# First attention of a five-stage tower: each head's scores from its own 51 partitions instead of 128 half-zero ones

## The chip, the cores and the metric

The kernel runs on the 8 NeuronCores of one Trainium2 chip. Every core takes 2 of the 16 images and runs the same program with no exchange between cores. The metric is the device time of the slowest core, in microseconds (us). About 2% is what a measurement of this kernel tells from no change.

## The reference

A tower of five stages on tokens of 64 channels, 1024 tokens an image: embedding, causal attention with 8 heads of 8 channels, mixture of experts, full attention with 4 heads of 16 channels, and a sliced attention. The change touches the first attention alone:

```python
q = q.reshape(Bq, Tq, H, HD).transpose(0, 2, 1, 3)      # H = 8, HD = 8, Tq = 1024 here
att = jnp.einsum('bhqd,bhkd->bhqk', q, k) * (1.0 / math.sqrt(HD))
att = jnp.where(causal[None, None], att, jnp.float32(-jnp.inf))
att = jax.nn.softmax(att, axis=-1)
y = jnp.einsum('bhqk,bhkd->bhqd', att, v)
```

## The kernel before

Queries and keys are split into three bf16 parts each, and the products that matter are laid out as a longer contraction: a head has `R = 6 * hd + 3` rows, 51 in the first attention and 99 in the second. The last 3 rows carry the row maximum of the scores (against rows of ones on the other side), so that a score comes out with its maximum already subtracted. These rows go through a tensor in DRAM (`attn_stack`) and come back into `attn_qs` and `attn_ks`.

With 51 rows, two heads share the 128 partitions (`PACK = 2`): the even head has partitions 0 to 50, the odd head 64 to 114. `attn_qs` holds such pairs. `attn_ks` holds one block of columns for every head, 8 in all, of which only the partitions of that head are filled; the rest is zero. A score is then a matmul over all 128 partitions (`K = P`), in which the other head's queries meet zeros. The zeros come from four memsets on GpSimd at the start, and SyncE waits for them (`s_zero`) before the first read of the stack. With 99 rows, in the second attention, `PACK` is 1 and nothing is shared.

An attention does three things on TensorE (PE), in an order fixed by a table (`AttentionPlan`) and by `tower_order()`:

- **maxima** (`maximum`, L607): queries by keys for one head and 128 queries, up to 512 keys wide, into one of three PSUM banks. VectorE (DVE) reduces each to a row maximum (L739) and so frees the bank. 192 of these in the first attention;
- **scores** (`score`, L645): keys by queries, up to 512 queries wide, into one of three other banks. ScalarE (ACT) takes the exponential (L552). 192 again;
- **products** (`products`, L631): probabilities by values in f32, four heads side by side in 32 columns each.

Where a block crosses the causal diagonal, a further matmul follows at once on the same bank: it adds the mask, 128 columns wide, with the 128 by 128 identity as weights (L610 behind a maximum, L648 behind a score). Of the 384 maxima and scores of the first attention, 256 have a mask matmul behind them. In a step, two scores are issued, a maximum or more, a score, a maximum, the products of the step before, and a last score.

Heads come in fours (`GH = 4`, index `j`), so that neighbours in `j` lie on different partition halves. Other small matmuls named below: L616 turns the maxima, L716 the outputs, L670 makes queries and keys of the next image; L509 to L512 split them on DVE or POOL (GpSimd); L448 and L449 are SyncE's reads of the stack into `attn_qs` and `attn_ks`; L171 to L179 prepare the experts' weights. L1348, L1365, L1373 and L1441 belong to the last stage and are named only because their operands lie on 64 partitions or stand next to such ones.

Of the kernel before, what the change touches and what calls it, by code (L numbers as in the profile page):

```python
# [18 lines left out]
F32 = mybir.dt.float32  # L19
BF16 = mybir.dt.bfloat16  # L20
# [355 lines left out]
def attention_phase(nc, ctx, mem, banks, misc, norm, H, name, plan, item, io, h_ready, earlier, banks_free):  # L376
# [41 lines left out]

    s_const, s_fill, s_zero = sem("const"), sem("fill"), sem("zero")
    bias_added, v_set = sem("bias_added"), sem("v_set")  # L420
# [16 lines left out]
    def sync(sp):  # L437
        def fetch(b, half):

            wait_stored(sp, b, half)  # L440
            if b == 0 and half == 0:
                sp.wait_ge(s_fill, 32 * NB)
                if PACK == 2:
                    sp.wait_ge(s_zero, 4)
            for a in range(PACK):
                q_rows = stack[b, half, 0].rearrange("r (t a) x -> a r t x", a=PACK)[a]
                k_rows = stack[b, half, 1].rearrange("r (t a) x -> a r t x", a=PACK)[a]
                sp.dma_start(qs[b][64 * a:64 * a + R, half], q_rows).then_inc(stack_read[b][half], 16)  # L448
                sp.dma_start(ks[b][64 * a:64 * a + R, half, 0:heads].rearrange("p (t a) x -> p t a x", a=PACK)[:, :, a],  # L449
                             k_rows).then_inc(stack_read[b][half], 16)  # L450

# [62 lines left out]
    def gpsimd(pool):  # L514
        def step(what, b, arg):
            if what == "ln" and 4 in arg[1]:
                norm.pool_ln(pool, item + b, arg[0])
            elif what == "stack" and POOL_STORES and b == 0:
                store(pool, b, arg, 1, keys_written[arg])
            elif what == "parts" and arg[1] == "pool":  # L520
                split_qk(pool, b, arg[0])
            elif what == "consts":
                if PACK == 2:

                    for i in range(2):
                        pool.memset(qs[i][:].bitcast(F32), 0.0).then_inc(s_zero, 1)
                        pool.memset(ks[i][:].bitcast(F32), 0.0).then_inc(s_zero, 1)
        return step
# [60 lines left out]
    def tensor(pe):  # L589
        K = P if PACK == 2 else R  # L590
        fetched = []

        def maximum(k, m):
# [9 lines left out]
            for half in (qt // QT, kh):  # L603
                if (b, half) not in fetched:
                    pe.wait_ge(stack_read[b][half], 16 * 2 * PACK)
                    fetched.append((b, half))
            r = pe.matmul(out[:, 0:w], qs[b][0:K, qt // QT, hh // PACK, P * (qt % QT):P * (qt % QT) + P],  # L607
                          ks[b][0:K, kh, hh, 0:w], start=True, stop=not diag)
            if diag:
# [26 lines left out]
        def score(g, j):  # L636

            k, kt = plan.at[g]
            b, h0, qh = units[k]
            q0, w, diag = width(g)  # L640
            n = GH * g + j
            if n >= SCORES:
                pe.wait_ge(exp_done, n + 1 - SCORES)
            into = scores_t[:, n % SCORES, 0:w]
            r = pe.matmul(into, ks[b][0:K, kt // 4, h0 + j, P * (kt % 4):P * (kt % 4) + P],  # L645
                          qs[b][0:K, qh, (h0 + j) // PACK, q0 - 512 * qh:512], start=True, stop=not diag)
            if diag:
                r = pe.matmul(into[:, 0:P], identb[:], mask[:, 1, :], start=False, stop=True)  # L648
            r.then_inc(st_ready, 1)
# [1037 lines left out]
def vit_tower_kernel(nc, io, out):  # L1687
    with ExitStack() as ctx:
# [68 lines left out]
        with ExitStack() as scope:  # L1757
            attn["probs"] = sb("attn_probs", [P, 2 * 4, 512], scope=scope)
            attn["qs"] = [sb(f"attn_qs{i}", [P, 2, 4, T // 2], BF16, scope) for i in range(2)]
            attn["ks"] = [sb(f"attn_ks{i}", [P, 2, 8, T // 2], BF16, scope) for i in range(2)]  # L1760
        late = ("wt", "rn", "sa", "at", "zz", "ot", "res")
# [179 lines left out]
```

## Time and profile before

| what | value |
|---|---|
| time, median of 3 runs | 581.98 us (581.77 to 596.88) |
| profiled execution, span of the slowest core (core 6) | 587.5 us |
| profiled execution, spans of the eight cores | 570.7 to 587.5 us |
| PE busy | 479.1 us (82%), 2819 instructions |
| PE weight loads | 198.0 us, beside the matmuls |
| DVE busy | 367.6 us (63%) |
| ACT busy | 274.2 us (47%) |
| POOL busy | 138.4 us (24%) |

The profile gives the span of an execution, from its first to its last instruction; no other time of the profiled execution is at hand, and its span of 587.5 us is already 5.5 us above the median of the runs. The first attention is the stretch from 58 to 230 us of that span. A busy PE is not one at its peak: matmuls overlap, so what one costs in a dense stream is the distance from its start to the next start.

### The profile page before, as it was taken

Reading aid. Unit: us, or ns where it says so; the run is one execution under the profiler, and the core shown is the slowest. Engines: PE = TensorE matmul, PEld = TensorE weight load, DVE = VectorE, ACT = ScalarE, POOL = GpSimd, SP = SyncE. Lnnn points to the kernel's source line nnn. Section 1 sums busy time; section 2 is a strip of 40 time slices with the busy share of each in tenths; the row PEclk is TensorE's granted clock in tenths of the full one; section 3 lists DMA queues with packets and bytes.
Section 4 is the critical chain, followed back from the end, with each engine's and each line's share of the span. In section 5 each row is a group of like instructions: output and inputs, shape, how many; then the busy total and the mean of one; then the engine's idle time right before and its main releaser. Section 6 shows DMA issues by size and latency. Waiting matters only on the chain.

```text
span 587.5 us, 7778 instructions; the slowest of 8 cores (570.7 to 587.5 us)
## 1 busy us (share of the span) xinstructions
PE 479.1 (82%) x2819; PEld 198.0 (34%) x2856; DVE 367.6 (63%) x765; ACT 274.2 (47%) x541; POOL 138.4 (24%) x123
## 2 busy tenths in 40 slices
PE   7870789963999899879977997769899989758986
PEld 3340333421535433323322332232324322324443
DVE  3340899778778954065836789458877752577711
ACT  0130124640555679647543443325665688535421
POOL 7120000366000030054363223212013030264300
PEclk9785688875789999999987999788999899989999
DMA  7531140033200000000003300021340000000000
GB/s 211 169 107 66 58 149 3 11 92 88 64 2 2 3 1 2 0 2 2 1 13 97 74 37 0 3 51 58 66 100 1 1 1 1 2 0 1 1 19 19
DMA packets 19494, 23.13 MB, mean 39 GB/s; under 512 B 7113, under 2 KB 17193, under 8 KB 18816
## 3 DMA queue, kind: packets, MB, share of 16 engines
q1 hardware_dynamic: 19168, 21.85, 13.2%
q0 software_dynamic: 288, 0.79, 0.5%
q8 instruction: 23, 0.38, 0.3%
q14 instruction: 15, 0.12, 0.1%
HBM read 15.66 MB, written 7.11 MB: 39 GB/s over the span
## 4 chain that ended last, share of the span: by engine, by line
PE 46%; DVE 26%; ACT 7%; issue 7%; SPq 6%; DMA 5%; POOL 4%; another core or an unknown queue 0%; ACTq 0%; DVEq 0%; POOLq 0%
DVE attn_mxp L739 9%; PE banks L607 8%; PE banks L631 8%; PE banks L645 7%; PE banks L1014 3%; PE banks L963 3%; ACT attn_probs L552 3%; DMA attn_ks<-attn_stack 3%; SPq L497 2%; PE banks L1434 2%; PE banks L1344 1%; DMA tok_x<-tok_x_dram 1%; PE banks L670 1%; SPq L464 1%; POOL norm_stat L73 1%
## 5 line engine op out<-in xcount | busy, mean ns | idle before, releaser
L739 DVE TENSOR_REDUCE attn_mxp<-banks 128x1 f32<-128x512 f32 (+3 forms) x320 | 178.6, 605 | 54.2 <-PE banks L610 30.2
L552 ACT ACTIVATE attn_probs<-banks 128x512 f32<-128x512 f32 (+3 forms) x320 | 151.8, 537 | 113.6 <-PE banks L648 64.4
L607 PE MATMUL banks<-attn_ks,attn_qs 99*128 99x512 bf16 (+4 forms) x311 | 111.3, 384 | 48.3 <-DMA attn_ks<-attn_stack 28.0
L645 PE MATMUL banks<-attn_qs,attn_ks 99*128 99x512 bf16 (+4 forms) x311 | 102.5, 374 | 10.4 <-ACT attn_probs L552 4.7
L631 PE MATMUL banks<-attn_probs,attn_v 128*32 128x512 f32 (+3 forms) x640 | 80.7, 578 | 1.2 <-ACT attn_ot L543 0.6
L607 PEld LDWEIGHTS banks<-attn_ks,attn_qs 128*128 128x128 bf16 (+1 forms) x320 | 31.9, 102 | 128.0 <-DVE attn_mxp L739 76.0
L944 ACT ACTIVATE moe_hs<-banks,moe_b 128x512 f32<-128x512 f32 x64 | 43.9, 688 | 56.5 <-PE banks L1014 53.8
L897 POOL TENSOR_TENSOR moe_yt<-moe_yt,moe_yw 128x512 f32<-128x512 f32 x28 | 35.6, 1270 | 107.3 <-DVE moe_yw L1061 106.7
L73 POOL TENSOR_TENSOR norm_stat<-norm_stat,norm_mhalf 128x4 f32<-128x4 f32 x16 | 16.3, 1027 | 181.4 <-DVE norm_stat L67 181.3
L1014 PE MATMUL banks<-norm_xt,moe_w1p 128*128 128x512 bf16 x181 | 54.9, 411 | 1.9 <-ACT attn_ot L543 1.0
L645 PEld LDWEIGHTS banks<-attn_qs,attn_ks 128*128 128x128 bf16 (+1 forms) x320 | 31.5, 103 | 65.6 <-ACT attn_probs L552 44.7
L963 PE MATMUL banks<-moe_hs,moe_w 128*64 128x512 f32 x128 | 38.1, 677 | 5.6 <-ACT moe_hs L944 5.0
L610 PE MATMUL banks<-attn_mask,identb 128*128 128x128 bf16 x128 | 30.7, 249 | 0.5 <-DVE attn_mxp L739 0.3
L1014 PEld LDWEIGHTS banks<-norm_xt,moe_w1p 128*128 128x128 bf16 x192 | 18.4, 104 | 31.8 <-issue 8.6
L1061 DVE TENSOR_TENSOR moe_yw<-banks,moe_ws 128x512 f32<-128x512 f32 x28 | 19.0, 685 | 15.8 <-PE banks L963 15.7
L648 PE MATMUL banks<-attn_mask,identb 128*128 128x128 bf16 x128 | 28.1, 231 | 0.2
L1223 POOL TENSOR_TENSOR sl_wn<-sl_es,sl_rs 128x512 f32<-128x512 f32 x16 | 16.7, 1047 | 45.1 <-DVE sl_rs L1474 45.1
L1344 PE MATMUL banks<-sl_wn,norm_xn 128*65 128x512 f32 x32 | 17.6, 632 | 8.6 <-ACT sl_wt L1275 8.3
L1538 DVE TENSOR_REDUCE sl_mx<-banks 128x8 f32<-128x512 f32 x16 | 10.9, 678 | 19.3 <-PE banks L1457 19.2
L631 PEld LDWEIGHTS banks<-attn_probs,attn_v 128*32 128x32 f32 x640 | 13.0, 110 | 22.3 <-ACT attn_probs L552 11.0
L246 PE MATMUL banks<-tok_x,tok_mw 128*64 128x512 f32 x64 | 18.0, 713 | 2.8 <-DMA tok_x<-tok_x_dram 2.8
L1315 ACT ACTIVATE sl_es<-sl_ls 128x512 f32<-128x512 f32 x16 | 10.1, 630 | 21.1 <-DVE sl_ls L1540 18.0
(203 smaller groups left out, 589.9 us busy)
## 6 DMA issues: line engine op xcount, KB each, us to landing
attn_stack<-attn_parts SPq DMA_DIRECT2D x14, 192.0 KB, 2.8
tok_x<-tok_x_dram SPq DMA_DIRECT2D x2, 1152.0 KB, 8.5
tok_x<-tok_x_dram SPq DMA_DIRECT2D x2, 1024.0 KB, 11.2
attn_stack<-attn_parts SPq DMA_DIRECT2D x14, 128.0 KB, 2.8
attn_qs<-attn_stack SPq DMA_DIRECT2D x8, 204.0 KB
attn_ks<-attn_stack SPq DMA_DIRECT2D x8, 204.0 KB
attn_qs<-attn_stack SPq DMA_DIRECT2D x4, 396.0 KB
attn_ks<-attn_stack SPq DMA_DIRECT2D x4, 396.0 KB
```

What stands on the lines that cost most here:

```text
L552: act_e.activation(probs[:, GH * slot + j, 0:w], scores_t[:, n % SCORES, 0:w], ACT.Exp, scale=SCALE).then_inc(exp_done, 1)
L607: r = pe.matmul(out[:, 0:w], qs[b][0:K, qt // QT, hh // PACK, P * (qt % QT):P * (qt % QT) + P], ks[b][0:K, kh, hh, 0:w], start=True, stop= ...
L610: r = pe.matmul(out[:, w - P:w], identb[:], mask[:, 0, :], start=False, stop=True)
L631: r = pe.matmul(out_t[32 * j:32 * j + 32, q0 - 512 * qh:512], vv[b][:, kt, h0 + j, :], probs[:, GH * slot + j, 0:w], start=(kt == 0), stop ...
L645: r = pe.matmul(into, ks[b][0:K, kt // 4, h0 + j, P * (kt % 4):P * (kt % 4) + P], qs[b][0:K, qh, (h0 + j) // PACK, q0 - 512 * qh:512], sta ...
L648: r = pe.matmul(into[:, 0:P], identb[:], mask[:, 1, :], start=False, stop=True)
L739: dve.tensor_reduce(mxp[:, k % 4, j, qt % QT, kh:kh + 1], banks[:, plan.bank[n], 0:w], AX.X, ALU.max)\
L897: pool.tensor_tensor(yt[:, half, :], yt[:, half, :], yw[:, p % 2, :], ALU.add).then_inc(pair_added, 1)
L944: a.activation(hs[:, s % 4, :], zb[:, s % 2, :], ACT.Relu, bias=b1[:, s % E:s % E + 1])\
L963: r = pe.matmul(yb[64 * k:64 * k + 64, p % 2, :], w2[:, 2 * p % E + k, :], hs[:, (2 * p + k) % 4, :], start=True, stop=True, skip_group_ch ...
L1014: r = pe.matmul(zb[:, s % 2, :], w1p[w][:, e, :], x[b][:, 4 * half:4 * half + 4, :].rearrange("p t q -> p (t q)"), start=(k == 0), stop=(k ...
L1344: r = pe.matmul(xwp[0:C + 1, :], norm.xn[b][:, t, :], w, start=(t == 0), stop=(t == NT - 1))
```

## The change

The key tensor of the first attention shrinks from 8 to 4 blocks, packed as the query tensor is. A head's maxima and scores read only that head's 51 partitions, from partition 0 or from 64, on both sides. In the built program these 384 matmuls then carry a tile of 64 rows by 128 columns at row 0 or row 64 of the array, where they carried one of 128 by 128; the mask matmuls keep 128 by 128, the products 128 by 32. The four memsets and the wait for them go.

```diff
-            if b == 0 and half == 0:
-                sp.wait_ge(s_fill, 32 * NB)
-                if PACK == 2:
-                    sp.wait_ge(s_zero, 4)
...
-                sp.dma_start(ks[b][64 * a:64 * a + R, half, 0:heads].rearrange("p (t a) x -> p t a x", a=PACK)[:, :, a],
-                             k_rows).then_inc(stack_read[b][half], 16)
+                sp.dma_start(ks[b][64 * a:64 * a + R, half], k_rows).then_inc(stack_read[b][half], 16)
...
-            elif what == "consts":
-                if PACK == 2:
-                    for i in range(2):
-                        pool.memset(qs[i][:].bitcast(F32), 0.0).then_inc(s_zero, 1)
-                        pool.memset(ks[i][:].bitcast(F32), 0.0).then_inc(s_zero, 1)
...
-        K = P if PACK == 2 else R
+        def rows(hh):
+            return slice(64 * (hh % PACK), 64 * (hh % PACK) + R)
...
-            r = pe.matmul(out[:, 0:w], qs[b][0:K, qt // QT, hh // PACK, P * (qt % QT):P * (qt % QT) + P],
-                          ks[b][0:K, kh, hh, 0:w], start=True, stop=not diag)
+            r = pe.matmul(out[:, 0:w], qs[b][rows(hh), qt // QT, hh // PACK, P * (qt % QT):P * (qt % QT) + P],
+                          ks[b][rows(hh), kh, hh // PACK, 0:w], start=True, stop=not diag)
...
-            r = pe.matmul(into, ks[b][0:K, kt // 4, h0 + j, P * (kt % 4):P * (kt % 4) + P],
-                          qs[b][0:K, qh, (h0 + j) // PACK, q0 - 512 * qh:512], start=True, stop=not diag)
+            r = pe.matmul(into, ks[b][rows(hh), kt // 4, hh // PACK, P * (kt % 4):P * (kt % 4) + P],
+                          qs[b][rows(hh), qh, hh // PACK, q0 - 512 * qh:512], start=True, stop=not diag)
...
-            attn["ks"] = [sb(f"attn_ks{i}", [P, 2, 8, T // 2], BF16, scope) for i in range(2)]
+            attn["ks"] = [sb(f"attn_ks{i}", [P, 2, 4, T // 2], BF16, scope) for i in range(2)]
```

The `s_fill` wait itself stays. On PE no instruction moves. Its order in a dense stretch of the first attention (maxima with masks, a product, an unmasked score), before:

```order
234 L610 MATMUL banks<-attn_mask,identb 128x128
235 L607 MATMUL banks<-attn_ks,attn_qs 128x384
236 L610 MATMUL banks<-attn_mask,identb 128x128
237 L631 MATMUL banks<-attn_probs,attn_v 32x512 x4
238 L607 MATMUL banks<-attn_ks,attn_qs 128x384
239 L610 MATMUL banks<-attn_mask,identb 128x128
240 L645 MATMUL banks<-attn_qs,attn_ks 128x512
241 L607 MATMUL banks<-attn_ks,attn_qs 128x384
```

And the same place on PE after the change, where the line numbers are smaller because lines above went away (L601 is L607 of before, L604 is L610, L625 is L631, L640 is L645, L643 is L648):

```order
234 L604 MATMUL banks<-attn_mask,identb 128x128
235 L601 MATMUL banks<-attn_ks,attn_qs 128x384
236 L604 MATMUL banks<-attn_mask,identb 128x128
237 L625 MATMUL banks<-attn_probs,attn_v 32x512 x4
238 L601 MATMUL banks<-attn_ks,attn_qs 128x384
239 L604 MATMUL banks<-attn_mask,identb 128x128
240 L640 MATMUL banks<-attn_qs,attn_ks 128x512
241 L601 MATMUL banks<-attn_ks,attn_qs 128x384
```

Row for row the same: the size printed is that of the output, which did not change. What changed is that L601 and L640 now name a 64-row tile and their neighbours do not.

On POOL, the start of the program before:

```order
7 L104 MEMSET norm_xn 128x8 x2
8 L105 MEMSET norm_x 128x1024
9 L526 MEMSET attn_qs 128x2048
10 L527 MEMSET attn_ks 128x4096
11 L526 MEMSET attn_qs 128x2048
12 L527 MEMSET attn_ks 128x4096
13 L73 ISA
14 L73 TENSOR_TENSOR norm_stat<-norm_stat,norm_mhalf 128x4 x2
```

And after:

```order
7 L104 MEMSET norm_xn 128x8 x2
8 L105 MEMSET norm_x 128x1024
9 L73 ISA
10 L73 TENSOR_TENSOR norm_stat<-norm_stat,norm_mhalf 128x4 x2
11 L494 DMA attn_stack<-attn_parts 64x3x512
```

The four memsets are gone, and nothing else on POOL changed its place.

## Rows read from the trace of the kernel before

**Rows 1.** Spans and mean granted TensorE clock of the cores.
```profile
core 2: 570.7 us, clock 0.931
...
core 6: 587.5 us, clock 0.887
```

**Rows 2.** Chain of waits, 57 to 230 us: shares of that stretch by line.
```profile
by line: DVE attn_mxp L739 19.3%; PE banks L631 14.6%; PE banks L607 14.5%; PE banks L645 11.8%; DMA attn_ks<-attn_stack 6.4%; ACT attn_probs L552 5.2%; issue 4.0%; PE banks L610 3.8%; PE banks L648 2.5%; DVE moe_b2r L177 2.4%; DVE moe_b2r 
```

**Rows 3.** Stretches of the first attention: busy us of each engine, granted clock, DMA.
```profile
core 6: us, PE busy (x) PEld busy (x) DVE busy (x) ACT busy (x) POOL busy (x), PEclk, DMA share, GB/s
58.00:72.00 14.00, 11.09 (x65) 5.24 (x67) 12.16 (x34) 1.15 (x3) 0.00 (x0) 0.67 0.19 63
72.00:82.00 10.00, 7.65 (x30) 2.42 (x29) 10.00 (x22) 2.77 (x6) 0.00 (x0) 0.81 0.61 221
82.00:100.00 18.00, 16.73 (x117) 6.81 (x118) 16.77 (x40) 7.13 (x20) 0.00 (x0) 0.81 0.01 2
100.00:119.00 19.00, 17.59 (x120) 8.89 (x123) 13.80 (x33) 11.02 (x26) 5.45 (x5) 0.81 0.09 19
119.00:144.00 25.00, 9.56 (x56) 4.69 (x55) 21.54 (x25) 7.34 (x15) 19.52 (x9) 0.63 0.36 90
144.00:187.00 43.00, 42.57 (x309) 19.29 (x314) 31.69 (x75) 23.56 (x56) 0.00 (x0) 0.83 0.09 27
187.00:208.00 21.00, 19.36 (x168) 9.81 (x168) 19.26 (x47) 12.88 (x33) 1.99 (x2) 1.00 0.01 2
208.00:230.00 22.00, 20.03 (x174) 7.94 (x178) 10.17 (x31) 18.48 (x42) 3.35 (x3) 1.00 0.01 1
```

**Rows 4.** The same stretches, mask matmuls alone (first count: matmuls).
```profile
58.00:72.00 14.00, 8.34 (x32) 3.85 (x33) 0.67 0.19 63
72.00:82.00 10.00, 1.82 (x8) 0.74 (x7) 0.81 0.61 221
82.00:100.00 18.00, 7.24 (x33) 3.50 (x33) 0.81 0.01 2
100.00:119.00 19.00, 5.28 (x23) 2.57 (x24) 0.81 0.09 19
144.00:187.00 43.00, 17.81 (x80) 8.54 (x80) 0.83 0.09 27
187.00:208.00 21.00, 7.08 (x34) 3.32 (x34) 1.00 0.01 2
208.00:230.00 22.00, 4.11 (x20) 1.96 (x20) 1.00 0.01 1
```

**Rows 5.** PE in order of time: start, duration, matmuls at a change of tile.
```profile
205.84 0.33 PE L607 MATMUL banks<-attn_ks,attn_qs 128*128 128x384 bf16 x1
206.00 0.22 PE L610 MATMUL banks<-attn_mask,identb 128*128 128x128 bf16 x1
206.15 1.07 PE L631 MATMUL banks<-attn_probs,attn_v 128*32 128x512 f32 x8
...
453.43 0.48 PE L1373 MATMUL banks<-sl_wk,sl_wq 64*64 64x64 f32 x4 [0.78 <-DVE sl_wvo L1489]
453.84 0.61 PE L645 MATMUL banks<-attn_qs,attn_ks 99*128 99x512 bf16 x1
...
564.47 0.60 PE L1348 MATMUL banks<-ident,sl_wn 128*128 128x128 f32 x4
565.00 0.47 PE L1441 MATMUL banks<-ident,sl_ot 64*128 64x64 f32 x8
```

**Rows 6.** PE in order of time: one half of L1441 alone.
```profile
584.33 0.46 PE L1441 MATMUL banks<-ident,sl_ot 64*128 64x64 f32 x4 [0.29 <-ACT sl_ot L1307]
```

**Rows 7.** In order of time: SyncE's stack reads, and PE's two long waits.
```profile
43.22 3.51 SPq L448 DMA_DIRECT2D attn_qs<-attn_stack  x1
46.77 2.99 SPq L449 DMA_DIRECT2D attn_ks<-attn_stack  x1
...
57.97 0.26 PE L607 MATMUL banks<-attn_ks,attn_qs 128*128 128x128 bf16 x1 [15.29 <-DMA attn_ks<-attn_stack]
...
143.69 0.29 PE L607 MATMUL banks<-attn_ks,attn_qs 128*128 128x128 bf16 x1 [6.03 <-DVE attn_mxp L739]
```

More of the change, by code:

```diff
@@ L417, in attention_phase @@
     stack = nc.dram_tensor(f"{name}_stack", [NB, 2, 2, R, heads, T // 2], BF16, kind="Internal").ap()
-    s_const, s_fill, s_zero = sem("const"), sem("fill"), sem("zero")
+    s_const, s_fill = sem("const"), sem("fill")
     bias_added, v_set = sem("bias_added"), sem("v_set")
@@ L644, in score @@
             into = scores_t[:, n % SCORES, 0:w]
-            r = pe.matmul(into, ks[b][0:K, kt // 4, h0 + j, P * (kt % 4):P * (kt % 4) + P],
-                          qs[b][0:K, qh, (h0 + j) // PACK, q0 - 512 * qh:512], start=True, stop=not diag)
+            hh = h0 + j
+            r = pe.matmul(into, ks[b][rows(hh), kt // 4, hh // PACK, P * (kt % 4):P * (kt % 4) + P],
+                          qs[b][rows(hh), qh, hh // PACK, q0 - 512 * qh:512], start=True, stop=not diag)
             if diag:
```

## The prediction, made before the changed kernel ran

> **What bounds the kernel now.** I read the spans of the cores first. The slowest, core 6, takes 587.5 us at a mean granted clock of 0.887; core 2 takes 570.7 us at 0.931 [rows 1]. Then the chain of waits over the first attention, 57 to 230 us: the matmuls of maxima, scores, products and masks (L607, L645, L631, L610, L648) hold 47% of it and DVE's maximum L739 19% [rows 2]. Who waits for whom changes within this stretch, so I read the engines stretch by stretch [rows 3]. From 58 to 72 us and from 82 to 100 us PE and DVE are both nearly full and take turns. From 72 to 82 us DVE is busy for 10.00 of 10 us: DVE sets the time. From 100 to 119 us PE does, with 17.59 of 19 us. From 119 to 144 us PE is busy for 9.56 of 25 us; DVE and POOL are full. From 144 to 187 us PE is busy for 42.57 of 43 us. From 187 to 208 us PE and DVE are level, and from 208 to 230 us ACT's exponentials are nearly full at 18.48 of 22 us, with PE at 20.03.
>
> A matmul on this path is paid by the distance to the next start. L607 at 205.84 has 384 columns and L610 starts 0.16 us later, which is 384 columns at 2.4 GHz [rows 5]. Nothing in that depends on how many of the 128 rows do work.
>
> **What goes: the zero rows themselves.** Removing them saves nothing by itself, since a 51-row matmul streams as many columns as a 128-row one.
>
> **What goes: memsets, their wait, the spread layout of the keys.** The memsets are off the path. The first maximum waits 15.29 us for the keys' read, and the reads of the stack that end this wait are issued at 43.22 and 46.77 us [rows 7], behind the stores of the stack, which need the queries and keys computed; the memsets run at the very start of the program, on an engine with nothing to do between. I take 0. If the cover were gone, they would cost their own length. The keys' read now lands in one piece per partition, as the queries' read does already. That cost is not in the trace; its nearest rows are the two issues, 3.51 us for the queries and 2.99 us for the keys [rows 7], so the layout of the queries is 0.5 us dearer to issue or no different. I take 0, with 0.5 us either way. For the second image the same read is hidden: PE waits for DVE until 143.69 us, long after the keys are there.
>
> **What comes: changes of tile size.** PE issues its matmuls in the same order. But before, a score or maximum and the mask behind it had the same tile, 128 by 128; now it is 64 by 128, then 128 by 128, then 64 by 128 for the next head. What does such a change cost? In a stream of one tile size, a matmul starts 0.17 us before the end of the one ahead: L607 runs from 205.84 to 206.17 and L610 starts at 206.00. At a change of size it starts 0.07 us before that end: L610 ends at 206.22 and L631, with a 128 by 32 tile, starts at 206.15. Two rows show it with 64-row tiles. L1348 (128 by 128) ends at 565.07 and L1441 (64 by 128) starts at 565.00: 0.07. L1373 (64 by 64) ends at 453.91 and L645 (128 by 128) starts at 453.84: 0.07 [rows 5]. So a change costs 0.10 us of PE's time, into 64 rows and out of them. All three are alike; the two with 64 rows have f32 on the 64-row side. I take 0.10. From below the bound is 0 (a change of row count between bf16 matmuls is not in the trace); from above it is 0.17, the whole overlap.
>
> The Trainium skill bears on this: "TensorEngine Tiling (Array Packing)", Tiling Modes, says that changing the tiling mode, not just the tile, drains the TensorE. The trace agrees that something is lost, 0.10 us of the 0.17 us. Read literally, as no overlap at all, the rule would give the 0.17 us, and a total that is worked out as a rival below.
>
> How many? Each of the 256 mask matmuls brings a change ahead of it, and one behind it unless the next matmul changed size anyway (a product). Counted in the program's order, 488 changes are new, 1.9 a mask: 0.19 us a mask. By stretch, with the masks of [rows 4]:
>
> 58 to 72 us: 32 masks, 6.1 us. DVE is full for 12.16 of 14 us and takes turns with PE; I put two thirds on the path, 4.1. 72 to 82 us: 8 masks, 1.5 us, under a full DVE: 0. 82 to 100 us: 33 masks, 6.3 us; PE had 1.3 us free; 4.5. 100 to 119 us: 23 masks, 4.4 us, less some of PE's 1.4 free us: 3.8. 119 to 144 us: 12 masks, hidden in PE's 15 idle us: 0. But this stall is not a fixed time that could take up what came before: it consists of the second image's queries and keys, made by PE at 119 us, split on POOL, and then the experts' weights on POOL and DVE in lockstep, so it moves with PE at 119 us. 144 to 187 us: 80 masks, 15.2 us, all on the path, as PE has 0.4 us free. 187 to 208 us: 34 masks, 6.5 us, PE 19.36 and DVE 19.26 of 21 us: 4.0. 208 to 230 us: 20 masks, 3.8 us, mostly under ACT: 1.5. Sum of all that is added 43.8 us, of it on the path 33.1 us.
>
> **What comes: two halves at once.** Neighbouring scores or maxima without a mask between, on different partition halves and in different banks, can now run side by side. The trace shows it: four L1441 matmuls on one half take 0.46 us [rows 6], and eight, four on each half, take 0.47 us [rows 5]. In the new order, if a matmul on the other half starts with its neighbour and one on the same half queues, the runs of maskless neighbours save 22,144 columns: 9.2 us at 2.4 GHz, 11.4 us at the granted 0.81. Of these, 4,096 columns lie where DVE sets the time, and others where PE idles after 119 us or waits for ACT after 208 us. I take half, 5.5 us, on the path; the bounds are 0 and 11.4 us.
>
> The skill's page "TensorE: Matmul & The Clock Gate", Part 3, gives 3.07 times for four matmuls of 32 rows side by side, and recommends slicing small contractions so. By it alone the change should pay. It does so here only for 128 of 384 matmuls; the trace agrees with the rule and says why it is worth little.
>
> **Sum.** +33.1 - 5.5 = +27.6 us. The profiled core would go from 587.5 to 615.1 us. The runs' median is 5.5 us lower, and I carry the difference over unchanged: 582.0 + 27.6 = 609.6 us, +4.7%.
>
> **Rivals.** First, the price is right but more of it is hidden: PE's free time and DVE's and ACT's turns take up more than I allow. If only the stretch in which PE alone sets the time counts (144 to 187 us, 15.2 us) and half of the three before (82 to 119 and 58 to 72 us: 6.2 us), less the full 11.4 us of overlap, the sum is 15.2 + 6.2 - 11.4 = +10 us: 592 us, within 2%. Against it: PE's chain through these stretches [rows 2].
>
> Second, the full price: 0.17 us at each change. The part on the path becomes 33.1 x 1.7 = 56.3 us; less 5.5 gives +51 us, 633 us. Against it: all three changes in the rows are at 0.10 us.
>
> Third, the other side: changing only the row count between bf16 matmuls costs nothing, and the overlap alone remains: 582.0 - 5.5 = 576.5 us, at best 570.6 us with all 11.4 us. The place is every mask in 82 to 208 us; it decides when a change costs less than 5.5 / 33.1 of 0.10 us, 0.017 us. Against it: L1348 to L1441 is just this change of row count and costs 0.10 us.
>
> Fourth, the granted clock. Core 6 has 0.81 from 72 to 119 us and 1.00 after 187 us [rows 3], and core 2, at a higher mean clock, is 16.8 us shorter [rows 1]. If PE with gaps in its stream were granted 1.00 throughout, some 10 us of the sum would be given back: 599 us or, with the first rival, no change. If instead those gaps brought the 0.5 of an idle PE into this stretch, it would take over 630 us. The stretch from 72 to 82 us, where PE is 7.65 of 10 us busy and keeps 0.81, speaks against a fall. That the change doesn't do what it says is excluded: the built program carries the 64-row tiles.
>
> **How the numbers follow.** Forecast, 0.10 us a change mostly exposed, 600 to 620 us: 0.62. Mostly hidden, or given back by the clock, 585 to 593 us: 0.17. Full price or a lower clock, about 633 us: 0.10. Changes for nothing, 571 to 580 us: 0.11. Its lower half, 4 in 100, would be faster by over 2% (under 570.3 us) only with help from the clock, and I give faster 0.04, within 2% 0.24, slower 0.72. The range takes the forecast, the mostly hidden case from 587 us and the lower part of the full price up to 625 us.
>
> **What would show it.** In the profile after: the matmul behind a mask or ahead of it starts 0.07 us before the other's end, not 0.17, some 488 times; PE in what was 144 to 187 us takes about 15 us longer with the same streams; DVE's L739 and ACT's L552 keep their mean durations and wait more; two maskless scores on different halves start within a few hundredths of a us. The memsets are gone and the first L607 still starts near 58 us. The prediction is wrong if neighbours of a mask keep their 0.17 us of overlap, or if what is lost there doesn't lengthen the stretch.

## The result, and the profile after

The changed kernel takes 701.2 us (median; 699.5 to 703.1) against 583.4 us for the kernel before, run beside it: ratio 1.204, interval 1.196 to 1.213. The prediction said 609.6 us, 587 to 625. The sign was right; the size was over four times what was forecast, 118 us and not 28. The kernel before has executions, its profiled one among them, in which some cores are granted 0.81 for a part of the first attention in which others have 1.00; the ratios leave the slower executions out.

The first view is again the spans and clocks of the cores, for [rows 1]:

```profile
core 2: 688.8 us, clock 0.754
...
core 6: 697.7 us, clock 0.751
```

Core 6 has gone from 587.5 us at 0.887 to 697.7 us at 0.751, and all eight cores lie between 0.740 and 0.790. Where is that clock lost? The first attention of core 6, in stretches (busy us of each engine, then PE's granted clock), against [rows 3]:

```profile
core 6: us, PE busy (x) PEld busy (x) DVE busy (x) ACT busy (x) POOL busy (x), PEclk, DMA share, GB/s
60.00:100.00 40.00, 37.78 (x126) 11.14 (x125) 28.33 (x62) 5.78 (x12) 0.00 (x0) 0.50 0.20 70
100.00:140.00 40.00, 40.00 (x162) 11.69 (x162) 23.02 (x50) 14.93 (x35) 3.96 (x4) 0.50 0.01 1
140.00:180.00 40.00, 26.24 (x109) 8.26 (x101) 25.41 (x34) 10.16 (x20) 21.00 (x11) 0.59 0.34 89
180.00:220.00 40.00, 40.00 (x158) 10.31 (x158) 18.42 (x42) 14.42 (x30) 0.00 (x0) 0.50 0.02 5
220.00:260.00 40.00, 40.00 (x155) 11.92 (x154) 16.30 (x32) 12.79 (x30) 0.00 (x0) 0.50 0.00 1
260.00:300.00 40.00, 40.00 (x172) 11.85 (x170) 22.97 (x51) 15.55 (x34) 3.68 (x4) 0.50 0.00 1
300.00:340.00 40.00, 38.80 (x183) 10.46 (x179) 9.08 (x36) 21.10 (x44) 1.67 (x2) 0.50 0.00 1
```

The granted clock is 0.50, 1.2 GHz, in nearly the whole first attention (it is 0.99 only from 155 to 162 us), with PE busy for 40.00 of 40 us in four of the seven stretches. Before, it was 0.63 to 0.83 up to 187 us and 1.00 after that. The other engines are no longer level with PE: DVE was full at 72 to 82 us, and now has over 11 us free in every stretch. The experts' first L1009 starts at 355.6 us; its counterpart L1014 started at 243.8 us, so the first attention of before ran on past the 230 us at which it was taken to end. All of the 110 us on core 6 lies in the first attention; from there to the end the two kernels take 342 and 344 us. The time goes with the clock from core to core as well: in this execution core 3 is back at 1.00 from 300 to 350 us and takes 675.1 us, and core 0 is still at 0.50 there and takes 697.0 us.

The groups of instructions over the first attention, before (58 to 243 us) and after (56 to 356 us): busy, mean ns of one, idle time before them and what ended it:

```profile
L739 DVE TENSOR_REDUCE attn_mxp<-banks 128x1 f32<-128x512 f32 (+3 forms) x192 | 97.1, 552 | 34.5 <-PE banks L610 30.2 <-PE banks L607 3.2
L552 ACT ACTIVATE attn_probs<-banks 128x512 f32<-128x512 f32 (+3 forms) x192 | 83.6, 494 | 78.0 <-PE banks L648 64.4 <-PE banks L645 11.4 <-remote 1.8
...
L734 DVE TENSOR_REDUCE attn_mxp<-banks 128x1 f32<-128x512 f32 (+3 forms) x192 | 105.3, 557 | 114.5 <-PE banks L604 76.9 <-PE banks L601 32.0
L543 ACT ACTIVATE attn_probs<-banks 128x512 f32<-128x512 f32 (+3 forms) x192 | 89.8, 491 | 176.4 <-PE banks L643 133.2 <-PE banks L640 40.4
```

DVE's maxima and ACT's exponentials keep their lengths. They wait 114.5 and 176.4 us, where they waited 34.5 and 78.0 us, mostly for a mask. The chain of waits over the same stretch, for [rows 2], now has DVE's maximum, L734, at 1.2% where L739 had 19.3%:

```profile
by line: PE banks L601 23.0%; PE banks L625 22.4%; PE banks L640 19.5%; PE banks L604 9.3%; PE banks L643 9.2%; PE banks L711 2.2%; issue 1.7%; DVE moe_b2r L173 1.4%; DVE moe_b2r L177 1.4%; PE banks L665 1.2%; DVE attn_mxp L734 1.2%; DVE mo
```

PE in order of time, for [rows 5] and the wait of [rows 7] (start, duration):

```profile
55.65 0.26 PE L601 MATMUL banks<-attn_ks,attn_qs 51*128 51x128 bf16 x1 [15.16 <-DMA attn_ks<-attn_stack]
55.84 0.29 PE L604 MATMUL banks<-attn_mask,identb 128*128 128x128 bf16 x1
56.06 0.28 PE L601 MATMUL banks<-attn_ks,attn_qs 51*128 51x128 bf16 x1
56.28 0.29 PE L604 MATMUL banks<-attn_mask,identb 128*128 128x128 bf16 x1
```

From start to start it is 0.22 us. The 128 columns are 0.107 us at 1.2 GHz, so the change of size adds 0.11 us, and L601 starts 0.07 us before the end of the mask. The wait for the keys' read, 15.16 us, is what it was. And the two halves do run at once, at 297.76 us:

```profile
297.54 0.29 PE L604 MATMUL banks<-attn_mask,identb 128*128 128x128 bf16 x1
297.76 0.61 PE L640 MATMUL banks<-attn_qs,attn_ks 51*128 51x512 bf16 x1
297.76 0.60 PE L601 MATMUL banks<-attn_ks,attn_qs 51*128 51x512 bf16 x1
```

The price of a change and the overlap are there as forecast. What the forecast's sum has no term for is the clock.

What the price consists of can be read from the weight loads (PEld). Before, at one size, and after, at changes of size:

```profile
205.84 0.10 PEld L610 LDWEIGHTS banks<-attn_mask,identb 128*128 128x128 bf16 x1
...
241.02 0.10 PEld L604 LDWEIGHTS banks<-attn_mask,identb 128*128 128x128 bf16 x1 [0.22 <-issue]
241.02 0.29 PE L604 MATMUL banks<-attn_mask,identb 128*128 128x128 bf16 x1
```

Before, the mask's weights are loaded from 205.84 us on, while the maximum ahead of it streams, and its matmul starts at 206.00 us [rows 5]. After, load and matmul start together, at 241.02 us: the load no longer runs ahead. A load takes 0.10 us at either clock, which is the price of a change; that the price is this load is a reading of the start times, and no run tests it by itself.

### The profile page after: what moved, and what is told of

Read it like the earlier page. It is cut to its first block, busy times and chain, and to the rows that moved or that the text cites. A ratio compares the mean times of both kernels' runs of the same rounds, so it can differ in the third digit from the quotient of the medians.

```text
span 697.7 us, 7811 instructions; the slowest of 8 cores (675.1 to 697.7 us)
## 1 busy us (share of the span) xinstructions
PE 600.7 (86%) x2856; PEld 208.9 (30%) x2856; DVE 375.3 (54%) x765; ACT 281.6 (40%) x541; POOL 128.1 (18%) x119
## 4 chain that ended last, share of the span: by engine, by line
PE 64%; DVE 17%; issue 5%; DMA 4%; ACT 4%; POOL 3%; SPq 3%; ACTq 0%; DVEq 0%; POOLq 0%
PE banks L601 13%; PE banks L625 12%; PE banks L640 10%; PE banks L604 4%; PE banks L643 4%; DVE attn_mxp L734 4%; PE banks L1009 3%; PE banks L958 3%; DMA attn_ks<-attn_stack 2%; SPq L494 2%; PE banks L1429 2%; PE banks L1339 1%; DMA tok_x<-tok_x_dram 1%; POOL norm_stat L73 1%; PE banks L711 1%
## 5 line engine op out<-in xcount | busy, mean ns | idle before, releaser
L734 DVE TENSOR_REDUCE attn_mxp<-banks 128x1 f32<-128x512 f32 (+3 forms) x320 | 186.5, 607 | 131.7 <-PE banks L604 76.9
L543 ACT ACTIVATE attn_probs<-banks 128x512 f32<-128x512 f32 (+3 forms) x320 | 157.9, 535 | 209.4 <-PE banks L643 133.2
L601 PE MATMUL banks<-attn_ks,attn_qs 99*128 99x512 bf16 (+4 forms) x320 | 140.1, 458 | 41.2 <-DMA attn_ks<-attn_stack 21.5
L640 PE MATMUL banks<-attn_qs,attn_ks 99*128 99x512 bf16 (+4 forms) x320 | 125.8, 453 | 7.9 <-ACT attn_probs L543 3.6
L625 PE MATMUL banks<-attn_probs,attn_v 128*32 128x512 f32 (+3 forms) x640 | 106.4, 749 | 0.8 <-ACT attn_probs L543 0.4
L601 PEld LDWEIGHTS banks<-attn_ks,attn_qs 51*128 51x128 bf16 (+1 forms) x320 | 31.0, 101 | 129.6 <-DVE attn_mxp L734 64.9
L1009 PE MATMUL banks<-norm_xt,moe_w1p 128*128 128x512 bf16 x192 | 57.7, 414 | 0.8 <-ACT attn_ot L534 0.8
L640 PEld LDWEIGHTS banks<-attn_qs,attn_ks 51*128 51x128 bf16 (+1 forms) x320 | 29.6, 102 | 81.5 <-ACT attn_probs L543 41.0
L604 PE MATMUL banks<-attn_mask,identb 128*128 128x128 bf16 x128 | 37.0, 289 | 0.0
L643 PE MATMUL banks<-attn_mask,identb 128*128 128x128 bf16 x128 | 36.6, 286 | 0.0
L1009 PEld LDWEIGHTS banks<-norm_xt,moe_w1p 128*128 128x128 bf16 x192 | 18.5, 104 | 31.0 <-ACT moe_hs L939 8.9
L604 PEld LDWEIGHTS banks<-attn_mask,identb 128*128 128x128 bf16 x128 | 13.4, 105 | 45.7 <-issue 42.7
L643 PEld LDWEIGHTS banks<-attn_mask,identb 128*128 128x128 bf16 x128 | 13.4, 104 | 44.5 <-issue 42.1
L818 DVE RECIPROCAL attn_rden<-banks 128x16 f32<-128x16 f32 x12 | 3.1, 255 | 35.0 <-PE banks L711 35.0
L625 PEld LDWEIGHTS banks<-attn_probs,attn_v 128*32 128x32 f32 x640 | 14.8, 127 | 23.2 <-issue 10.2
```

The costliest lines, as they stand in the source:

```text
L543: act_e.activation(probs[:, GH * slot + j, 0:w], scores_t[:, n % SCORES, 0:w], ACT.Exp, scale=SCALE).then_inc(exp_done, 1)
L601: r = pe.matmul(out[:, 0:w], qs[b][rows(hh), qt // QT, hh // PACK, P * (qt % QT):P * (qt % QT) + P], ks[b][rows(hh), kh, hh // PACK, 0:w], ...
L604: r = pe.matmul(out[:, w - P:w], identb[:], mask[:, 0, :], start=False, stop=True)
L625: r = pe.matmul(out_t[32 * j:32 * j + 32, q0 - 512 * qh:512], vv[b][:, kt, h0 + j, :], probs[:, GH * slot + j, 0:w], start=(kt == 0), stop ...
L640: r = pe.matmul(into, ks[b][rows(hh), kt // 4, hh // PACK, P * (kt % 4):P * (kt % 4) + P], qs[b][rows(hh), qh, hh // PACK, q0 - 512 * qh:5 ...
L734: dve.tensor_reduce(mxp[:, k % 4, j, qt % QT, kh:kh + 1], banks[:, plan.bank[n], 0:w], AX.X, ALU.max)\
```

## The experiments

**First four: which half of the change holds the clock?** The change brings two things, 64-row tiles and changes of size. "Changes" held that the changes bring the 0.50, "rows" that the 64-row tiles do. Two kernels take one thing each, and two leave the masks out, which removes what is changed to.

The changed kernel, every mask as two matmuls on its head's own half (none of the new changes of size is left, 256 more matmuls):

```diff
-                r = pe.matmul(out[:, w - P:w], identb[:], mask[:, 0, :], start=False, stop=True)
+                for i in range(2):
+                    side = slice(64 * (hh % 2), 64 * (hh % 2) + 64)
+                    r = pe.matmul(out[:, w - P:w], idh[side, i, :], mh[side, i, 0, :], start=False, stop=i == 1)
```

> The changed kernel, but each mask matmul is split into two matmuls of 64 rows on the head's own partition half, so that scores, maxima and masks all keep one tile size and 488 changes of size go; 256 more matmuls of 128 columns (13.7 us at 2.4 GHz) come. Theory of the changes (the clock stays at 0.50 because of what the changes of tile size do to PE's stream): the granted clock in the first attention is as in the kernel before, 0.81 to 1.00, and the time is 583.4 + 10 - 5.5, about 588 us (580 to 596). Theory of the rows (it stays at 0.50 because the matmuls use 64-row tiles): 0.50 through the first attention, 118 + 13.7 - 9.2 us of streams taken twice, 11 us of old changes and 16 us of waits, 272 us where the changed kernel has 299: about 674 us.

Measured: 591.0 us, ratio 1.012 (1.004 to 1.020). "Changes" holds in the time and "rows" falls. The clock comes back, but later than in the kernel before, where the stretch from 60 to 100 us has 0.78 and 180 to 220 us has 1.00:

```profile
60.00:100.00 40.00, 37.71 (x246) 17.54 (x243) 34.38 (x83) 8.57 (x21) 0.00 (x0) 0.50 0.24 76
...
180.00:220.00 40.00, 36.14 (x355) 17.01 (x359) 30.66 (x73) 25.18 (x59) 5.34 (x5) 0.96 0.01 2
```

The kernel before, on 128 rows, with every mask as two column halves of 128 by 64:

```diff
-                r = pe.matmul(out[:, w - P:w], identb[:], mask[:, 0, :], start=False, stop=True)
+                for c in range(2):
+                    r = pe.matmul(out[64 * c:64 * c + 64, w - P:w], identb[:, 64 * c:64 * c + 64], mask[:, 0, :], ...
```

> The kernel before, with full 128-row scores and maxima, but each mask matmul is split into two column halves of 128 rows by 64 columns, which brings the same 488 changes of tile size and no 64-row tile. Theory of the changes: 0.50 through the first attention, as in the changed kernel but without its overlap of two halves (18 us at 1.2 GHz): about 715 us. Theory of the rows: the clock is as in the kernel before and only the 0.10 us a change is paid, 33 us on the path: about 616 us.

Measured: 631.2 us, ratio 1.082 (1.075 to 1.089). Here "changes" falls: the cores keep mean clocks of 0.894 to 0.925, and the profiled one has 1.00 from 90 to 130 us. The changes' own price can be read at 1.00. In order of time:

```profile
184.50 0.33 PE L607 MATMUL banks<-attn_ks,attn_qs 128*128 128x384 bf16 x1
184.76 0.25 PE L611 MATMUL banks<-attn_mask,identb 128*64 128x128 bf16 x2
184.94 0.44 PE L720 MATMUL banks<-ident,attn_ot 128*128 128x128 f32 x2
```

The mask starts 0.26 us after a maximum of 384 columns (0.16 us): 0.10 us for the change. The pair and the change behind it take 0.18 us. The 48.7 us of this kernel would be 0.10 us for each of the 488 changes, but they are not the changes alone. The pair of column halves takes some 0.02 us more than one mask (0.16 us with its change, below), about 5 us for 256 of them, and the clock is lower for longer at the start (0.68 on the profiled core from 60 to 100 us). On cores of nearly equal mean clock, core 2 here (613.9 us, 0.925) and core 3 of before (576.5 us, 0.926), the difference is 37.4 us. So an estimate of what the changes themselves cost end to end is 32 us, and the rest of their price is hidden.

The changed kernel and the kernel before, both with all masks of the first attention left out (their probabilities are then not causal):

```diff
-            if diag:
-                r = pe.matmul(out[:, w - P:w], identb[:], mask[:, 0, :], start=False, stop=True)
```

> The changed kernel with all mask matmuls of the first attention left out (its scores are then not masked). Nearly all changes of size go with them. Theory of the changes: clock as before, 583.4 us less 10 us of masks and 5.5 us of overlap: about 568 us. Theory of the rows: 0.50 through the first attention, 299 us less 54 us of changes and 27 us of masks, 218 us: about 620 us.

> Control for the run before it: the kernel before with the same mask matmuls left out. Both theories: clock as in the kernel before, 583.4 us less three quarters of 13.7 us of masks, about 573 us.

Measured: 590.2 us, ratio 1.013 (1.003 to 1.022), and 576.8 us, ratio 0.987 (0.979 to 0.996). The first lies midway between its two expectations (568 and 620 us), the control where it was expected. Tiles of 64 rows, with no masks between, cost 13 us (590.2 against 576.8), though more of them overlap. From 60 to 100 us the granted clock is 0.50 with them:

```profile
60.00:100.00 40.00, 35.85 (x130) 7.65 (x129) 36.04 (x86) 11.01 (x27) 0.00 (x0) 0.50 0.22 72
```

The masks on 128 rows are worth only 6 us altogether. Each thing alone holds the clock down for longer at the start, and neither keeps it down: +8.5 us for the one (with 256 more matmuls), +48.7 us for the other, and +118 us for both. By this subtraction some 60 us exist only where both are.

**Four with part of the change.** If the clock falls at some dose, how do the times lie between? Scores alone and maxima alone, on the wide layout of the keys:

```diff
-                          ks[b][0:K, kt // 4, h0 + j, ...
+                          ks[b][64 * (j % PACK):64 * (j % PACK) + R, kt // 4, h0 + j, ...
```

> The kernel before, its wide layout of the keys kept, with only the scores as 51-row matmuls; maxima stay on 128 rows. It has 399 changes of tile size in the first attention against 95 before and 586 after: 304 are new. Theory 'price alone': a change costs what it did in 128x64 column halves of the mask, 49 us for 488, 0.10 us each, and the clock recovers as there: 583 + 30 = 613 us. Theory 'held clock': 64-row tiles together with changes keep the granted clock at 0.50 through the first attention, and any fair number of changes does it: 583 + 30 + some 50 = 660 to 680 us, with 0.50 in nearly all stretches from 60 us on. Theory 'in proportion': 304/491 of the 118 us of the changed kernel: 656 us, by 0.50 in about two thirds of the stretches.

> The kernel before, wide layout of the keys kept, with only the maxima as 51-row matmuls; scores stay on 128 rows. 416 changes of tile size, 321 of them new. 'Price alone': 583 + 32 = 615 us. 'Held clock': 660 to 680 us, with 0.50 nearly throughout. 'In proportion': 321/491 of 118 us, 660 us. If it matters which operation holds the 64-row tile (the maxima lie in the stretches in which PE also sets the time, the scores spread evenly), this run and the one with the scores alone differ by over 10 us.

The changed kernel with the maxima's masks alone in 64-row matmuls (the edit of the first experiment, at one of its two places), and with masks put off until two have gathered:

```diff
+        def hold(*what):
+            held.append(what)
+            if len(held) == 2:
+                flush()
...
-                r = pe.matmul(out[:, w - P:w], identb[:], mask[:, 0, :], start=False, stop=True)
+                hold(out[:, w - P:w], 0, max_ready)
```

> The changed kernel with the masks of the maxima in two 64-row matmuls each, on the head's own half, and the masks of the scores left as they are: 366 changes of tile size, 271 of them new, and 128 more matmuls of 128 columns. All masks so gave 591 us, none 701 us. 'Price alone': 583 + 8 x 1/2 + 27 = 614 us. 'Held clock': 660 to 690 us. 'In proportion': 271/491 of the way from 591 to 701 us, 652 us.

> The changed kernel with the masks put off until two masked scores or maxima have been issued, then both masks one after the other: 412 changes of tile size, 317 of them new, the same matmuls otherwise, and neighbours on the two halves can now overlap where they are masked too. 'Price alone': 583 + 32 less 5 to 10 us of overlap = 605 to 610 us. 'Held clock': 650 to 680 us. 'In proportion': 317/491 of 118 us = 76 us, less the overlap: 650 us.

```
                             new changes  price alone  measured   ratio
scores alone in 64 rows          304          613        613.5    1.044 (1.036 to 1.053)
maxima alone in 64 rows          321          615        638.4    1.087 (1.078 to 1.096)
maxima's masks in 64 rows        271          614        640.8    1.093 (1.086 to 1.100)
masks in twos                    317        605-610      639.7    1.092 (1.084 to 1.100)
```

With scores alone, the time is that of "price alone", and the cores' mean clocks are near the usual ones (0.876 to 0.936, against 0.887 to 0.931). Maxima alone, with nearly as many changes, cost 25 us more: from 60 to 140 us the profiled core has 0.50 with them, and 0.76 and 0.77 with scores alone. So the number of changes doesn't decide by itself. This kernel and the two below it lie 23 to 35 us above "price alone" and 10 to 22 us below a share in proportion; "held clock" falls for all, as 0.50 is left at some point in each. How late differs even between cores in one execution. In the kernel with the maxima's masks in 64 rows, core 2 (638.9 us) and core 6 (611.7 us) from 180 us on:

```profile
180.00:220.00 40.00, 39.67 (x233) 14.11 (x233) 22.66 (x48) 17.90 (x42) 0.00 (x0) 0.72 0.01 1
220.00:260.00 40.00, 38.37 (x211) 13.51 (x209) 24.64 (x56) 19.65 (x42) 5.34 (x5) 0.64 0.00 1
```

```profile
180.00:220.00 40.00, 39.91 (x285) 15.87 (x285) 30.34 (x64) 22.30 (x55) 0.00 (x0) 1.00 0.01 2
220.00:260.00 40.00, 36.77 (x292) 14.04 (x291) 20.86 (x66) 29.57 (x63) 5.34 (x5) 0.96 0.01 2
```

The masks in twos also show the change between 64 and 128 rows at a clock of 1.00:

```profile
191.91 0.39 PE L657 MATMUL banks<-attn_qs,attn_ks 51*128 51x512 bf16 x1
192.23 0.23 PE L585 MATMUL banks<-attn_mask,identb 128*128 128x128 bf16 x1
192.39 0.39 PE L615 MATMUL banks<-attn_ks,attn_qs 51*128 51x512 bf16 x1
```

0.32 us after 512 columns (0.213 us) and 0.16 us after 128 (0.053 us): 0.11 us each way.

**Is it the start?** The first attention begins after a 15 us wait at 0.50. 120 matmuls of identity times mask fill the wait, in the changed kernel, in the kernel before and in the one with masks in 64 rows:

```diff
+            if item == 0 and not fetched:
+                for i in range(120):
+                    pe.matmul(out[:, 0:2 * P], identb[:], mask[:].rearrange("p k c -> p (k c)"),
+                              start=True, stop=True)
```

> The changed kernel with 120 more matmuls on PE in the wait for the keys' read (40 to 56 us): identity times mask, 128 rows, 256 columns each, into the bank that the first maximum overwrites. They end about when the wait does. Theory 'history': the clock is 0.50 because PE comes out of an idle wait, and what follows only fails to raise it; started at 0.81 or 1.00 it stays there until the next wait (at about 130 us), and the time falls to some 660 us. Theory 'what runs': it falls to 0.50 within a few us of the first maxima whatever was before, and the time stays within 1% of 701 us.

> The kernel before with the same 120 matmuls in the same wait: the control. Its first attention starts at 0.50 for 2 to 12 us; both theories give a gain of 0 to 5 us: 578 to 583 us.

> The kernel with every mask in two 64-row matmuls (591 us; 0.50 from 58 to 105 us, then mostly 1.00), with the same 120 matmuls in the wait. 'History': the 0.50 of 58 to 105 us goes, worth 10 to 20 us: 571 to 581 us, and possibly faster than the kernel before, since neighbours on two halves overlap and no change of size is left. 'What runs': 589 to 593 us with the same 0.50.

Measured: 704.5 us (before: 584.4; no interval); 586.9 us, ratio 0.999 (0.993 to 1.005); 593.8 us, ratio 1.020 (1.015 to 1.024). Of the changed kernel so:

```profile
40.00:56.00 16.00, 13.90 (x128) 12.28 (x126) 0.79 (x2) 0.00 (x0) 0.00 (x0) 1.00 0.32 100
56.00:58.00 2.00, 1.42 (x8) 0.74 (x8) 0.74 (x3) 0.00 (x0) 0.00 (x0) 0.74 0.20 72
58.00:60.00 2.00, 2.00 (x9) 0.78 (x8) 1.35 (x5) 0.00 (x0) 0.00 (x0) 0.50 0.20 72
```

It enters at 1.00 and is at 0.50 from 58 us, as without the added matmuls. "History" falls, "what runs" holds. The gain hoped for with masks in 64 rows didn't come either.

**One part alone:** only the 128 maskless scores and maxima in 64-row tiles, so that a masked one and its mask keep one size.

```diff
-            r = pe.matmul(out[:, 0:w], qs[b][0:K, ...
+            r = pe.matmul(out[:, 0:w], qs[b][side(hh, diag), ...   # 0:K where diag, else the 51 rows
```

> The kernel before, wide layout of the keys kept, with only the 128 maskless scores and maxima as 51-row matmuls, so that masked ones and their masks keep one size: 238 changes of tile size, 143 new. By price alone, 0.10 us each, less 5 us of overlap: 583 + 14 - 5 = 592 us. If 64-row tiles lengthen the 0.50 of themselves by their number (384 of them without any mask cost 13 us), 4 us more: 596 us. If each new change costs what the changed kernel's did, 118/491 us: 617 us.

Measured: 597.3 us, ratio 1.014 (1.008 to 1.021); the ratio puts 8.4 us on the 584.4 us of before. Price alone gives 8.8 us: 143 changes at 0.10 us less the forecast's 5.5 us of overlap. The interval is 4.6 to 12.3 us, so this doesn't measure either term by itself. But here too the overlap doesn't pay for the changes that come with it.

**Which property holds it down?** Three kernels add work and leave the changes as they are: each mask two and four times (128 rows), or each masked score and maximum twice (64 rows). In the first two a mask is added more than once; the third writes the same scores again.

```diff
-                r = pe.matmul(out[:, w - P:w], identb[:], mask[:, 0, :], start=False, stop=True)
+                for i in range(4):
+                    r = pe.matmul(out[:, w - P:w], identb[:], mask[:, 0, :], start=False, stop=i == 3)
```

> The changed kernel with each mask matmul issued twice: 256 more matmuls of 128 rows and 128 columns, 13.7 us at 2.4 GHz and 27.3 us at 1.2 GHz; changes of tile size as in the changed kernel. Theory 'rows': 0.50 holds because so much of PE's work is in 64-row tiles; more work of 128 rows brings the clock back for part of the way: under 701 us, 670 to 700 us, though there is more to do. Theory 'changes': the number of changes holds it: 701 + 27 = 728 us.

> The changed kernel with each mask matmul issued four times: 768 more matmuls of 128 rows, 41 us at 2.4 GHz, 82 us at 1.2 GHz. 'Rows', and equally 'density' (more streaming between two changes brings the clock back, whatever its rows): some 631 + 41 = 672 us with 1.00 in most stretches. 'Changes': 701 + 82 = 783 us with 0.50 throughout.

> The changed kernel with each masked score and maximum issued twice into the same place, the mask once: 256 more matmuls in 64-row tiles, 81,920 columns, 34 us at 2.4 GHz and 68 us at 1.2 GHz; changes of tile size as in the changed kernel. 'Density': the clock comes back, 631 + 34 = 665 us. 'Rows' and 'changes': 0.50 stays, 701 + 68 = 769 us. With the run of four masks this tells the two apart: 672 and 769 us for 'rows', 672 and 665 us for 'density', 783 and 769 us for 'changes'.

Measured: 705.4 us, ratio 1.211 (1.202 to 1.220); 723.1 us, with executions from 705.2 to 729.4 us, too far apart for an interval; 761.3 us, ratio 1.307 (1.288 to 1.325). The last is 8 us under the 769 of "rows" and far from the 665 of "density". With four masks the cores part. Two of their spans, both of one die:

```profile
core 5: 726.1 us, clock 0.793
core 6: 670.2 us, clock 0.880
```

Core 5, then core 6, one execution, one program:

```profile
100.00:140.00 40.00, 39.85 (x209) 16.11 (x210) 20.17 (x46) 7.68 (x19) 0.00 (x0) 0.50 0.00 1
140.00:180.00 40.00, 39.44 (x219) 15.59 (x219) 16.62 (x37) 13.14 (x28) 5.44 (x5) 0.59 0.10 21
...
220.00:260.00 40.00, 40.00 (x209) 14.48 (x208) 15.84 (x36) 12.58 (x25) 0.00 (x0) 0.50 0.00 1
260.00:300.00 40.00, 40.00 (x211) 15.47 (x207) 12.31 (x24) 9.70 (x22) 0.00 (x0) 0.50 0.01 1
```

```profile
100.00:140.00 40.00, 40.00 (x214) 16.23 (x210) 18.30 (x39) 7.93 (x20) 0.00 (x0) 0.50 0.01 1
140.00:180.00 40.00, 32.33 (x264) 15.15 (x263) 27.48 (x43) 18.38 (x39) 19.47 (x12) 0.93 0.24 61
...
220.00:260.00 40.00, 40.00 (x348) 19.48 (x347) 21.62 (x47) 16.45 (x39) 0.00 (x0) 1.00 0.01 2
260.00:300.00 40.00, 38.88 (x348) 17.32 (x348) 21.81 (x51) 23.34 (x49) 5.34 (x5) 1.00 0.01 2
```

With the same instructions (though not at the same place among them), one core does 209 matmuls at 0.50 in the 40 us in which the other does 348 at 1.00. The load of the experts' first L1011 starts at 385.6 us on one and at 326.3 us on the other: 59 us between two cores that differ, in what the profile shows, by the clock. The shortest execution has such a pair too: 703.4 us at 0.823 and 667.7 us at 0.882, cores 1 and 2. Each score twice, on the slowest core, stays down:

```profile
220.00:260.00 40.00, 40.00 (x151) 9.44 (x150) 16.82 (x39) 13.11 (x25) 0.00 (x0) 0.50 0.00 1
260.00:300.00 40.00, 40.00 (x162) 10.57 (x158) 12.56 (x24) 9.30 (x22) 0.00 (x0) 0.50 0.00 1
```

The other seven have mean clocks of 0.752 to 0.776, where the eight of the changed kernel have 0.740 to 0.790.

"Changes" (783 and 769 us) and "density" (672 and 665 us) each miss one of the two. "Rows" meets both in kind: more work on 128 rows brings 1.00 back, more work on 51 rows doesn't. As the one cause it had fallen in the first experiment, where the clock came back with no score or mask left on 128 rows. What the runs bear out is narrower: where the changes are there, more work on 128 rows raises the clock. The four masks are also many short matmuls (768 more, against 256 for the scores), a rival that these two runs leave open. The two masks bear on it, with 256 more matmuls, as with the scores: their mean clocks are 0.780 to 0.805 in the profiled execution, which speaks for the rows, by a small margin. "Rows" said 672 us for four masks, which is near what six cores do (670 to 690 us), and 51 us less than the kernel's time, which the last core sets. Two masks cost 4 us where 27 were due at 0.50; the 705.4 us are still above the "under 701 us" of "rows".

## Why the prediction was wrong

**Zero rows, memsets, layout:** nothing saved, nothing lost. The wait for the keys' read is 15.16 us against 15.29. That a score of 51 rows streams as one of 128 held, but the sentence "Nothing in that depends on how many of the 128 rows do work" was true of columns per cycle only. How many cycles a us has did not stay as it was, once both 51 rows and changes of size were there.

**Price and number of changes:** right. 0.11 us at 1.2 GHz in the changed kernel, 0.10 to 0.11 us at 2.4 GHz in two experiments, against 0.10 forecast. The full price of 0.17 us, by the literal reading of the Trainium skill's "TensorEngine Tiling (Array Packing)", Tiling Modes, is in none of them.

**The share on the path:** near for the clock that it assumed. I put 33.1 of 43.8 us on it, and the column-half kernel pays about 32 us for its changes by the estimate above, 37.4 us at most at an equal clock. With scores alone in 64 rows it is two thirds as well: core 4 (591.0 us, 0.936) is 20.3 us above core 2 of before (570.7 us, 0.931) for 304 changes, 30 us if all were exposed. The 43.8 us leave out the 14 masks that run after 230 us. In the changed kernel the share did not hold, and that follows from the clock: with PE busy for 40.00 of 40 us there was little free time left to hide a change in, and all 488 at 0.11 us would be some 54 us, an estimate.

**Overlap:** right in kind, as at 297.76 us. Its size, -5.5 us, is measured by no run alone; the kernel with only the maskless matmuls in 64 rows agrees with it within a wide interval, and with no masks at all the 64-row tiles cost 13 us where the overlap should have given time back.

**The step that failed: the granted clock.** The fourth rival had it, "If instead those gaps brought the 0.5 of an idle PE into this stretch, it would take over 630 us", and I argued it away: "The stretch from 72 to 82 us, where PE is 7.65 of 10 us busy and keeps 0.81, speaks against a fall." That stretch is of 128-row matmuls. It tells how 0.81 takes idle time, and nothing of how it takes 51-row matmuls with a change of size at every mask; no stretch of the trace before had both. The forecast took the clock as given and charged the changes against it. With both, it was 0.50 over some 290 us of core 6's first attention, and by the subtraction above this combination costs some 60 us that neither part has by itself. What in the chip ties the clock to the two together stays open. Full size was also missing from the rival: all PE-bound streams at half speed, not a part of one stretch.

The Trainium skill, "TensorE: Matmul & The Clock Gate", Part 1, says that "the default state is throttled, and activity releases the throttle". The traces agree at the wait: from 40 to 56 us the changed kernel's PE has 0.58, and 1.00 with the 120 matmuls in it. The changed kernel also shows that a PE which the profile calls busy for 40.00 of 40 us can be in the throttled state.

## What to carry to other kernels

Before tiling a small contraction into row halves, count the size changes that come with it, charge 0.10 us for each, and ask of the granted clock as a term of its own, not as a remainder: here it was the largest. Keep what stands between the small tiles (masks, transposes) in the same tile size or leave the zero rows in, since no run here gained by leaving them out, and the kernel before kept the higher clock with them. A busy share near 100% with a granted clock of 0.50 is a finding, not a bound.

## What the runs showed of the hardware

- Matmuls of 51 rows alternating with masks of 128 rows kept PE of core 6 at 1.2 GHz for some 290 of 300 us, though it was busy for 262.82 of the 280 us from 60 to 340 us; with scores alone in 64 rows, or with changes between 128 by 128 and 128 by 64 tiles, the clock came back.
- Entering at 1.00 doesn't help: 1.00 to 56 us, 0.74 to 58 us, 0.50 after.
- The return to 1.00 comes at different times on different cores with the same program. With four masks core 6 has it from 140 to 174 us and again from 191 us, core 5 from 173 to 194 us and again only from 313 us, which goes with 59 us of time. What tips a core is open; no run here tells it.
- A change of tile size costs 0.10 to 0.11 us at either clock level, so it isn't a number of PE cycles at the granted clock: 0.11 us at 1.2 GHz would be half of that at 2.4 GHz. It is as long as a weight load, 0.10 us, which starts with its matmul at a change and ahead of it otherwise.
- Of all the variants only the kernel before without its masks has an interval that lies below 1 (ratio 0.987, 0.979 to 0.996), and all 256 masks are worth only 6 us there.
